# Product down and gated transpositions put further behind the product up in two row-fetching layers

## The diff under test

In the 64-expert layer down(n-1) becomes down(n-2), `hg` gets a third buffer, and FETCH, SEND, AHEAD go from 8, 4, 6 to 10, 8, 7. In the gated layer flip(n-1) becomes flip(n-2), down(n-2) becomes down(n-4) and turn(n+2) becomes turn(n+3); `xsT` and `hvT` get four buffers, `hv` three, and the transposed hidden rows use both banks of PSUM in turn, 384 columns in one bank, so that ScalarE copies all of them and VectorE none; `hv` is padded from 352 to 384 columns with zeros once; FETCH, SEND, AHEAD go from 8, 4, 6 to 10, 8, 8.

```diff
     E, F, FP, K, NJ = 8, 352, 384, 2, 3
     NT = T * K // P + E - 1
     NTP = 40
-    FETCH, SEND, AHEAD, ROUTED = 8, 4, 6, 2
+    FETCH, SEND, AHEAD, ROUTED = 10, 8, 8, 2
+    TURN, FLIP, DOWN = 3, 2, 4
...
-            xsT = sb("xsT", [P, 2, P])
-            gl, hv, hvT = sb("gl", [P, 2, F]), sb("hv", [P, 2, F]), sb("hvT", [P, 2, FP])
+            xsT = sb("xsT", [P, 4, P])
+            gl, hv, hvT = sb("gl", [P, 2, F]), sb("hv", [P, 3, FP]), sb("hvT", [P, 4, FP])
...
                     def flip(n):
                         pe.wait_ge(multiplied, n + 1)
-                        if n:
-                            pe.wait_ge(wide_kept, n)
-                            pe.wait_ge(rest_kept, n)
+                        if n >= 2:
+                            pe.wait_ge(h_kept, n - 1)
                         for j in range(NJ):
-                            f = wide(j)
-                            mm = nc.tensor.transpose(HT[0:f, j // 2, j % 2 * P:(j % 2 + 1) * P],
-                                                     hv[:, n % 2, j * P:j * P + f], c.ident[:, :])
+                            mm = nc.tensor.transpose(HT[:, n % 2, j * P:(j + 1) * P],
+                                                     hv[:, n % 3, j * P:(j + 1) * P], c.ident[:, :])
                         mm.then_inc(flipped, 1)
 
                     def down(n, at):
-                        pe.wait_ge(wide_kept, n + 1)
-                        pe.wait_ge(rest_kept, n + 1)
+                        pe.wait_ge(h_kept, n + 1)
                         if n:
                             pe.wait_ge(y_kept, n)
                         for j in range(NJ):
                             f = wide(j)
-                            mm = nc.tensor.matmul(YP[:, 0:D], hvT[0:f, n % 2, j * P:(j + 1) * P],
+                            mm = nc.tensor.matmul(YP[:, 0:D], hvT[0:f, n % 4, j * P:(j + 1) * P],
                                                   W2[0:f, bass.ds(at + j * P, P)], start=j == 0, stop=j == NJ - 1)
                         mm.then_inc(y_ready, 1)
...
-                    turn(0)
-                    turn(1)
+                    for n in range(TURN):
+                        turn(n)
                     pe.wait_ge(w_loaded, 48)
+                    pe.wait_ge(padded, 1)
...
                     for n in range(NT):
                         at[n] = pe.value_load(column[0:1, n:n + 1], min_val=0, max_val=(E - 1) * FP)
                         up(n, at[n])
-                        if n:
-                            flip(n - 1)
-                        if n + 2 < NT:
-                            turn(n + 2)
-                        if n >= 2:
-                            down(n - 2, at.pop(n - 2))
-                    flip(NT - 1)
-                    down(NT - 2, at.pop(NT - 2))
-                    down(NT - 1, at.pop(NT - 1))
-                    pe.wait_ge(wide_kept, NT)
-                    pe.wait_ge(rest_kept, NT)
+                        if n >= FLIP:
+                            flip(n - FLIP)
+                        if n + TURN < NT:
+                            turn(n + TURN)
+                        if n >= DOWN:
+                            down(n - DOWN, at.pop(n - DOWN))
+                    for n in range(NT, NT + FLIP):
+                        flip(n - FLIP)
+                        down(n - DOWN, at.pop(n - DOWN))
+                    for n in range(NT + FLIP, NT + DOWN):
+                        down(n - DOWN, at.pop(n - DOWN))
+                    pe.wait_ge(y_kept, NT)
...
-                    def rest(n):
-                        dve.wait_ge(flipped, n + 1)
-                        if n >= 2:
-                            dve.wait_ge(y_ready, n - 1)
...
-                            .then_inc(rest_kept, 1)
...
+                    nc.vector.memset(hv[:, :, F:FP], 0.0).then_inc(padded, 1)
...
-                    for n in range(NT):
-                        dve.wait_ge(gelued, n + 1)
-                        dve.wait_ge(v_ready, n + 1)
-                        if n >= 2:
-                            dve.wait_ge(flipped, n - 1)
-                        nc.vector.tensor_tensor(hv[:, n % 2, :], gl[:, n % 2, :], VP[:, n % 2, 0:F],
-                                                ALU.mult).then_inc(multiplied, 1)
-                        if n:
-                            rest(n - 1)
-                        if n >= 2:
-                            keep(n - 2)
-                    rest(NT - 1)
-                    keep(NT - 2)
-                    keep(NT - 1)
+                    for n in range(NT + DOWN):
+                        if n < NT:
+                            dve.wait_ge(gelued, n + 1)
+                            dve.wait_ge(v_ready, n + 1)
+                            if n >= 3:
+                                dve.wait_ge(flipped, n - 2)
+                            nc.vector.tensor_tensor(hv[:, n % 3, 0:F], gl[:, n % 2, :], VP[:, n % 2, 0:F],
+                                                    ALU.mult).then_inc(multiplied, 1)
+                        if n >= DOWN:
+                            keep(n - DOWN)
...
-                        if n >= 2:
-                            act.wait_ge(v_ready, n - 1)
-                        nc.scalar.copy(xsT[:, n % 2, :], XT[:, 0:P]).then_inc(xs_ready, 1)
...
-                    def wide_part(n):
+                        if n >= 4:
+                            act.wait_ge(v_ready, n - 3)
+                        nc.scalar.copy(xsT[:, n % 4, :], XT[:, 0:P]).then_inc(xs_ready, 1)
+
+                    def keep_h(n):
                         act.wait_ge(flipped, n + 1)
-                        if n >= 2:
-                            act.wait_ge(y_ready, n - 1)
-                        nc.scalar.copy(hvT[:, n % 2, 0:2 * P], HT[:, 0, 0:2 * P]).then_inc(wide_kept, 1)
...
-                    keep_rows(0)
-                    keep_rows(1)
-                    for n in range(NT):
-                        act.wait_ge(h_ready, n + 1)
-                        if n >= 2:
-                            act.wait_ge(multiplied, n - 1)
-                        nc.scalar.activation(gl[:, n % 2, :], HP[:, n % 2, 0:F], ACT.Gelu).then_inc(gelued, 1)
-                        if n:
-                            wide_part(n - 1)
-                        if n + 2 < NT:
-                            keep_rows(n + 2)
-                    wide_part(NT - 1)
+                        if n >= 4:
+                            act.wait_ge(y_ready, n - 3)
+                        nc.scalar.copy(hvT[:, n % 4, :], HT[:, n % 2, 0:FP]).then_inc(h_kept, 1)
+
+                    for n in range(TURN):
+                        keep_rows(n)
+                    for n in range(NT + FLIP):
+                        if n < NT:
+                            act.wait_ge(h_ready, n + 1)
+                            if n >= 2:
+                                act.wait_ge(multiplied, n - 1)
+                            nc.scalar.activation(gl[:, n % 2, :], HP[:, n % 2, 0:F], ACT.Gelu).then_inc(gelued, 1)
+                        if n >= FLIP:
+                            keep_h(n - FLIP)
+                        if n + TURN < NT:
+                            keep_rows(n + TURN)
...
     E, K, CAP = 64, 3, 64
     PAIRS = ring.PAIRS
-    FETCH, SEND, AHEAD, ROUTED = 8, 4, 6, 2
+    FETCH, SEND, AHEAD, ROUTED = 10, 8, 7, 2
...
-            hb, hg = sb("hb", [P, 2, 512]), sb("hg", [P, 2, 512])
+            hb, hg = sb("hb", [P, 2, 512]), sb("hg", [P, 3, 512])
...
                         if n + 2 < PAIRS:
                             turn(n + 2)
-                        if n:
-                            down(n - 1)
+                        if n >= 2:
+                            down(n - 2)
+                    down(PAIRS - 2)
...
                     for n in range(PAIRS):
                         add(n)
-                        if n:
-                            keep(n - 1)
+                        if n >= 2:
+                            keep(n - 2)
+                    keep(PAIRS - 2)
                     keep(PAIRS - 1)
...
                     for n in range(PAIRS):
                         act.wait_ge(b_added, n + 1)
-                        if n >= 2:
-                            act.wait_ge(y_ready, n - 1)
-                        nc.scalar.activation(hg[:, n % 2, :], hb[:, n % 2, :], ACT.Gelu).then_inc(gelued, 1)
+                        if n >= 3:
+                            act.wait_ge(y_ready, n - 2)
+                        nc.scalar.activation(hg[:, n % 3, :], hb[:, n % 2, :], ACT.Gelu).then_inc(gelued, 1)
                         if n + 2 < PAIRS:
                             keep_rows(n + 2)
```

(19 more changed lines are left out.)

## The computation

```python
def _L1_ffn_ref(x, gate_w, gate_b, w1, b1, w2, b2):   # 64 experts, 3 per token, at most 64 rows each
    ...
    buf = jnp.zeros((E, C, D), x.dtype).at[fe, pos].set(xf[tok], mode='drop')
    h = jax.nn.gelu(jnp.einsum('ecd,edh->ech', buf, w1) + b1[:, None, :], approximate=False)   # h: 512 wide
    y = jnp.einsum('ech,ehd->ecd', h, w2) + b2[:, None, :]
    rows = y[fe, jnp.minimum(pos, C - 1)] * (fg * valid.astype(x.dtype))[:, None]
    out = jnp.zeros_like(xf).at[tok].add(rows)
    ...
def _L2_ffn_ref(x, router_w, w1, v1, w2, bias):       # gated: 8 experts, 2 per token, 352 wide
    ...
    h = jax.nn.gelu(jnp.einsum('td,edf->tef', xt, w1), approximate=False) * jnp.einsum('td,edf->tef', xt, v1)
    y = jnp.einsum('tef,efd->ted', h, w2)
    yk = jnp.take_along_axis(y, expert_idx[:, :, None], axis=1)
    out = jnp.sum(expert_weights[:, :, None] * yk, axis=1) + bias
```

## Where the time went without the edit

| | us |
|---|---|
| median of 3 runs | 1467.67 |
| profiled execution, its own time | 1468.43 |
| its span | 1466.0 |
| TensorE (PE) busy | 1311.9, 89% |
| VectorE (DVE) busy | 827.0, 56% |
| ScalarE (ACT) busy | 699.6, 48% |
| GpSimd (POOL) busy | 514.2, 35% |
| rounds of the 64-expert layer, first product up to last product down | 318.8 to 421.8 |
| rounds of the gated layer, first product up to last product down | 1115.9 to 1213.5 |

### Profiler output for the unedited kernel

How to read it: one execution, slowest core, us unless ns; L and a number is a source line. 1 busy time by engine, 2 the same in 40 slices (tenths; PEclk the granted TensorE clock), 3 DMA queues, 4 the chain that set the end, 5 groups by cost and what they waited for, 6 DMA issues and landing times. The chain is left out here.

```text
span 1466.0 us, 19935 instructions
## 1 busy us (share of the span) xinstructions
PE 1311.9 (89%) x7055; PEld 571.2 (39%) x7055; DVE 827.0 (56%) x1364; ACT 699.6 (48%) x1216; POOL 514.2 (35%) x486
## 2 busy tenths in 40 slices
PE   5879789669987899999999999999977998887998
PEld 2214332239963333333333333333334774323443
DVE  4767677453345666656665666566355444623654
ACT  4454535532225666646664666466432444453222
POOL 1012201146622544445444444444504770320000
PEclk9999899879999999999999999999988999798999
DMA  9500400449421000000000000000051124000430
GB/s 265 215 1 12 120 2 1 155 151 404 176 101 64 1 1 1 1 1 1 1 1 0 1 1 1 1 1 0 1 189 31 51 53 126 1 1 1 116 74 14
DMA packets 40109, 85.75 MB, mean 58 GB/s; under 512 B 7582, under 2 KB 23070, under 8 KB 39262
## 3 DMA queue, kind: packets, MB, share of 16 engines
q1 hardware_dynamic: 28044, 70.44, 14.5%
q0 software_dynamic: 4544, 9.32, 2.2%
q10 hardware_dynamic: 7424, 4.72, 1.1%
HBM read 76.56 MB, written 11.04 MB: 60 GB/s over the span
## 5 line engine op out<-in xcount | busy, mean ns | idle before, releaser
L2660 ACT ACTIVATE a_prob<-a_TP 128x512 f32<-128x512 f32 x256 | 138.9, 595 | 123.6 <-PE a_TP L2431 121.8
L2795 DVE TENSOR_REDUCE a_lat<-a_SP 128x2 f32<-128x1024 f32 x128 | 155.7, 1216 | 62.9 <-PE a_SP L2395 62.9
L2923 POOL TENSOR_TENSOR a_acc<-a_prob 128x512 f32<-128x512 f32 x64 | 79.8, 1268 | 232.4 <-ACT a_prob L2660 232.4
L2427 PE MATMUL a_TP<-a_qn,a_kn 64*128 64x512 f32 x512 | 147.4, 641 | 2.6 <-ACT a_prob L2660 2.6
L2443 PE MATMUL a_MS<-a_prob,a_V 128*64 128x512 f32 x512 | 122.7, 599 | 0.2 <-ACT a_prob L2660 0.2
L3478 DVE TENSOR_REDUCE a_nm<-a_A 128x8 bf16<-128x616 f32 x84 | 66.7, 794 | 39.2 <-PE a_A L3161 39.2
L2932 POOL TENSOR_TENSOR a_acc<-a_acc,a_prob 128x512 f32<-128x512 f32 x64 | 79.8, 1268 | 18.4 <-ACT a_prob L2660 18.4
L2427 PEld LDWEIGHTS a_TP<-a_qn,a_kn 64*128 64x128 f32 x512 | 40.3, 185 | 104.6 <-issue 75.3
L2927 POOL TENSOR_TENSOR a_acc<-a_acc,a_prob 77x512 f32<-77x512 f32 x64 | 80.2, 1274 | 0.0
L3692 POOL TENSOR_TENSOR a_on<-a_osb,a_rden 128x512 f32<-128x512 f32 x9 | 11.5, 1280 | 163.8 <-ACT a_osb L3361 163.8
L2431 PE MATMUL a_TP<-a_negm,onesb 64*128 64x512 bf16 (+1 forms) x320 | 64.8, 378 | 0.0
(11 more groups left out here) (553 smaller groups left out, 2859.4 us busy)
## 6 DMA issues: line engine op xcount, KB each, us to landing
ring_w<-in_F_w SPq DMA_DIRECT2D x64, 512.0 KB, 9.2
f_wide<-weight_rows SPq DMA_DIRECT2D x24, 256.0 KB, 5.5
a_maskT<-in_maskT SPq DMA_DIRECT2D x1, 2304.0 KB
a_biasT<-in_biasT SPq DMA_DIRECT2D x1, 2304.0 KB
f_b<-in_F_b SPq DMA_DIRECT2D x1, 2048.0 KB, 8.2
token_rows<-f_xtok ACTq DMA_DIRECT2D x8, 256.0 KB, 7.1
a_biasQ<-in_biasQ SPq DMA_DIRECT2D x3, 616.0 KB, 5.1
ring_w<-expert_rows SPq DMA_DIRECT2D x4, 384.0 KB, 6.2
```

The source lines that it names most:

```text
L2427: nc.tensor.matmul(TP[0:n, h, :], keys(h), qn[half(h), r % 4, :], start=True, stop=False)
L2660: nc.scalar.activation(prob[0:n, 2 * k + h, :], TP[0:n, h, :], ACT.Exp, bias=rowneg[0:n, b:b + 1] if k == 0 else 0.0).then_inc(p_ready, 1)
L2795: nc.vector.tensor_reduce(lat[:, g % 2, 2 * u:2 * u + 2], SP[:, :, :], AX.X, ALU.max, negate=True).then_inc(s_used, 1)
L2923: nc.gpsimd.tensor_tensor(acc[:, h, :], prob[:, 2 + h, :], prob[:, 4 + h, :], ALU.add).then_inc(added, 1)
```

## Timing with the edit

New time over old: 1.0033, so close to no change.

The kernel after took 1471.46 us in the median of 34 runs (1465.44 to 1483.39), the kernel before 1467.66 us in 34 runs beside them. The ratio is 1.0033 with a 95% interval of 1.002 to 1.0046: slower, by 2.9 to 6.8 us. The ratio is not the quotient of the two medians: it stands for 4.8 us, where the medians differ by 3.8 us. The profiled execution of the kernel after took 1471.03 us, its span 1468.4 us (before 1468.43 and 1466.0).

What follows compares the result with a forecast made beforehand. TensorE was taken to bound the middle of both loops, with GpSimd nearly as tight in the gated layer. 1467.7 - 0.4 + 0.2 (net of -2.6 and +2.8) = 1467.5 us; stated 1467.0 us, range 1460 to 1472.

Steps and rivals of the forecast that it cites:

- 0.4 us won in the 64-expert layer: 64-expert layer, end of loop: the last product down no longer waits 0.42 us for its GELU, about -0.4 us.
- 2.6 us won in the gated layer: Gated layer: with 8 fetched ahead, two indirect transfers move before the first send, -2.6 us at 1.29 us each.
- 2.8 us lost there: Gated layer, loop start: the first send moves from 1126.7 to about 1129.5, +2.8 us.
- is then due when GpSimd has worked off its list: Gated layer, loop end: GpSimd's list of fetches and sends sets the last send; only TensorE gains from eight buffers.
- The third transposition ahead of the first product: Gated layer, loop start: products begin where this transposition ends its wait, at 1119.47 instead of 1115.9.
- The middle of both loops does not move: Middle of both loops: TensorE bounds, busy for all 25.00 us, so added slack wins nothing there.
- VectorE's wait of 4.4 us: Gated layer: eight send buffers remove VectorE's 4.4 us wait and TensorE's 1.7 us behind it.
- no wait for weights would follow: 64-expert layer: weights' slots come free one round later, but DMA engines only 0.53 busy, so no wait expected.

## Afterwards

### Why the prediction was wrong

The prediction was 1467.0 us, no change, from three terms: 0.4 us won in the 64-expert layer, 2.6 us won in the gated layer because two indirect transfers move ahead of the first send, and 2.8 us lost there because the first send comes later. Measured were 3.8 us more in the median, a ratio of 1.0033 (1.002 to 1.0046). The time stayed within 1% and inside the stated range of 1460 to 1472 us, but the kernel became slower, clear of the noise, where no change was forecast.

**The main cause of the measured outcome** is the longer drain of the gated loop, the time from its last product up to its last send. With the product down four rounds behind the product up, five products down and five sends are left behind the last product up, instead of three. From the start of the last product up to the last send it took 8.34 us, before 5.38 us. With the lag put back to two and all else of the gated change kept, it took 5.38 us again and the kernel 1466.41 us, a ratio of 1.0004 (0.9982 to 1.0026) to the kernel before, where the gated change alone took 1470.41 us; with a lag of three the drain took 6.85 us. Each round of lag costs 1.4 to 1.5 us at the end of the loop. The end of this loop is exposed: the gather that follows waits for the last send, and ScalarE starts on the first gathered rows 6.7 us behind it before and 6.6 us after. Of the 3.0 us, 1.3 us is the work of the two products down that moved behind the last product up (0.67 us each in the loop). That part would have cost nothing had the last product up come earlier by as much; why it did not stands further below.

**The step that failed** is the sentence that the last send "is then due when GpSimd has worked off its list". It took GpSimd as the limit up to the last send, so that a fetch done earlier was time won. In the kernel after, GpSimd stood idle for 5.2 us in seven pauses in the last 11 us, each time for rows that TensorE had not produced; 0.3 us of each is its usual gap between two transfers, so 3.1 us were lost. From the first send to the last, 68 transfers took 87.6 us in the kernel before; 66 took 86.4 us in the kernel after, not the 85.0 forecast. With a first send that came 3.2 us later instead of 2.8, the loop became 2.0 us longer in the two traces instead of 0.2. That a product down left for the end costs more than one in the loop was not in the sum at all. Behind the last product up they follow each other every 1.47 us (0.91 us product, 0.29 us copy, the rest the handing over), where in the loop the starts show 0.67 us from a product down to the next product up. Taking that wait away with a second bank gained 0.8 to 0.9 us of the 3, and then GpSimd's 1.27 us for each of the five sends set the end.

**Where the expected gain went.** The third transposition ahead of the first product moved the products from 1.13 to 4.24 us behind the loop's first fetch (predicted 4.71, where the kernel before had that transposition), and the first send to 15.15 us (predicted from 11.9 to about 14.7). The first proved harmless: with two transpositions ahead the first product came at 1.25 us again and the kernel took 1470.51 us, no less. The second cost something. GpSimd stood still for 2.36 us before its first send (0.39 us with a lag of three), and from then on it was the slower of the two engines: a fetch and a send took it 2.57 us, a round took TensorE 2.29 us in the middle of the loop. TensorE was full there only because rows had been fetched ahead. From the first send to the last fetch all six kernels with the changed gated loop took 68.0 to 68.1 us, so a later first send comes back as a later last fetch: with a lag of four at 15.15 and 83.2 us, with a lag of three at 13.16 and 81.2 us. In the last third TensorE then ran short of rows; these two transpositions of the kernel after, and the products behind them, waited for their rows:

```profile
1184.70 0.33 PE L1016 MATMUL f_XT<-ident,f_xs 128*128 128x128 f32 x1 [0.18 <-DMA f_xs<-token_rows,f_src]
...
1197.37 0.33 PE L1016 MATMUL f_XT<-ident,f_xs 128*128 128x128 f32 x1 [0.20 <-DMA f_xs<-token_rows,f_src]
```

The windows view gives the busy us (and instructions) of TensorE, its weight loads, VectorE, ScalarE and GpSimd, then the granted clock, the DMA share and GB/s. From 60 to 80 and from 80 to 93 us behind the loop's first fetch, for the kernel after:

```profile
1175.74:1195.74 20.00, 19.54 (x117) 15.17 (x116) 6.69 (x17) 9.27 (x26) 15.36 (x16) 1.00 0.18 51
1195.74:1208.74 13.00, 12.40 (x70) 9.27 (x69) 4.08 (x11) 5.31 (x13) 9.06 (x10) 1.00 0.25 56
```

and for the kernel with the lag of two:

```profile
1174.90:1194.90 20.00, 20.00 (x124) 15.88 (x123) 7.13 (x18) 9.73 (x27) 15.14 (x16) 1.00 0.18 52
1194.90:1207.90 13.00, 13.00 (x82) 10.36 (x81) 4.83 (x12) 6.13 (x16) 9.75 (x10) 1.00 0.21 52
```

TensorE's busy time (the number behind the comma) is 1.06 us short of the 33 us in the first and full in the second, and it understates the loss, since it counts modelled ends: the first has 187 instructions where the second has 206. The starts show the whole of it. From the 29th to the 37th product up, eight rounds took 21.0 us in the kernel after, 18.3 us with a lag of two, which is the pace of the middle, and 18.7 us with a lag of three. So the rows that came late cost 2.7 us, and the work that had moved to the end was not given back ahead of it. The same eight rounds took 20.6 us in the kernel before, with VectorE's wait for send buffers among them: the late rows took again the 2.3 us at most that the buffers could win there. With a lag of three instead of four and nothing else changed, at a like clock at the loop's start, the last product up came at 91.1 instead of 93.2 us and the whole loop took 98.0 instead of 101.4 us: this round of lag cost 1.4 us behind the last product up and 2.1 us ahead of it. With a lag of two the last product up came only at 93.1 us although no rows were missing. Its first three rounds took 8.4 us, against 6.0 us with a lag of three; 1.0 us of this is work that the longer lag puts later (an estimate: 0.67 us for a product down, 0.33 us for a set of transpositions), and the granted clock from 5 to 10 us was 0.50, against 0.77.

**What was right.** The middle of both loops does not move: TensorE is busy for all 25.00 us of either stretch before and after. The 64-expert layer gains about 0.5 us in its loop (103.54 and 103.69 us with the change, a mean of 104.15 in six traces without it; 0.4 was predicted), too little to show in its time alone, a ratio of 1.0004 (0.9986 to 1.0023). The four further send buffers remove VectorE's wait of 4.4 us, and with it the 1.1 us that TensorE waited behind it within the loop; the prediction counted 1.7 us there, of which 0.6 us belongs to the last product down and stays. That no wait for weights would follow held too, but on a lucky reading: the DMA share of 0.53 that it rested on is that of 370 to 395 us, and from 345 to 370 us the share was 1.02 before and after, with TensorE busy for all 25.00 us all the same.

**What stays open.** The longer drain is 3.0 us, and the medians of the whole kernel differ by 3.8 us; the rest is not accounted for term by term. The whole loop took 101.5 us in both traces with a lag of four and neither further edit, against 99.5 and 97.5 in the two with the loop of before, a difference of 2 to 4 us; the interval of the ratio allows 2.9 to 6.8 us. Each loop was traced once, and the clock at its start moves its end by about 1 us, so single traces do not settle the rest. Whether something beyond the drain and the rows that come late has a part is not shown. The buffers alone, with the order of before, were not tried, nor was turn(n+2) with the new lags.

### What to carry to other kernels

A deeper software pipeline is paid at its end: each round of lag leaves one more back half behind the last front half, without the front halves that hid its waits. Before lengthening a lag, look in the timeline of the loop's middle whether any wait of the limiting engine ends with the slack; here there was none, so a lag of four could bring nothing there and cost 3 us at the end. Price the drain by its own chain (product, copy, send), not by the pace of the loop or by the count of the engine that was busiest in the middle. And compare the pace per round of the engine that feeds the loop with that of the engine that looks full: here GpSimd needed 2.57 us and TensorE 2.29 us, so a full TensorE in the middle lived on rows fetched ahead, and what delayed GpSimd's first send came back in the last third.

### What the runs showed of the hardware

The clock that TensorE is granted at the start of the gated loop changes from one execution to the next, and it moves the loop's end. The first row below is of the kernel before, the second of the kernel with the 64-expert change alone, whose gated loop is the same; both are the windows view from 5 to 10 us behind the loop's first fetch.

```profile
1119.76:1124.76 5.00, 4.57 (x13) 3.01 (x13) 0.81 (x2) 1.61 (x5) 3.78 (x5) 0.66 0.25 52
```

```profile
1123.82:1128.82 5.00, 4.77 (x28) 3.44 (x27) 1.87 (x6) 2.28 (x7) 3.78 (x5) 1.00 0.24 50
```

In the kernel before, TensorE had waited 2.13 us for its third group of rows, the granted clock then was 0.66 on average, between 1.2 GHz (0.50) and 2.4 GHz (1.00), and 13 instructions were done; in the other the wait was 0.48 us, the clock stayed at 1.00, and 28 instructions were done in the same 5 us. Its last product up came 2.0 us earlier (92.15 against 94.13 us), but its third group of rows had also come 1.6 us earlier, so the clock's share of this is not shown. A cleaner pair are the gated change alone and the kernel with two banks at the end, which differ on TensorE only in the last four products down:

```profile
1117.85:1122.85 5.00, 4.91 (x16) 2.83 (x15) 1.04 (x2) 1.92 (x5) 3.78 (x5) 0.80 0.26 55
```

```profile
1119.94:1124.94 5.00, 5.00 (x12) 2.82 (x11) 0.98 (x2) 1.46 (x4) 3.78 (x5) 0.51 0.25 54
```

Both had waited alike for their third group of rows, 2.67 and 2.64 us; at 0.80 the first product down came at 13.71 us and the last product up at 93.20 us, at 0.51 they came at 14.76 and 94.43 us. Nothing else was found to differ up to the first product down, so two traces of one loop can differ by a good 1 us through the clock, and the wait ahead of it does not tell how low it stays. The Trainium skill says on the page "TensorE: Matmul & The Clock Gate", in the section on the clock gate, that "the default state is throttled, and activity releases the throttle"; the traces agree, at 0.66 behind a wait of 2.13 us and 1.00 behind one of 0.48 us, and back at 1.00 in the kernel before from 10 us on, with TensorE busy without a pause.

An indirect DMA is shown as about 1 us of GpSimd, but its rows come later. The fetch issued at 1114.76 for 1.51 us released TensorE's third transposition only at 1119.47, 3.2 us after its record had ended. The Trainium skill states on the page "Perfetto Trace Analysis", in the summary of the profiler's windows, that for a DMA issued by GpSimd the record ends with the making of the descriptors and leaves out the movement of the data; the 3.2 us agree.
